# A two-layer graph block with attention: the output turned by a transfer, delta's masks by selects, two transposing transfers for the probabilities

**Trace summary.** One profiled execution on the slowest core, in us unless ns is written; L12 is line 12 of the kernel. 1 busy time (PEld: TensorE's weight loads), 2 busy tenths in 40 slices (PEclk: granted clock), 3 DMA queues, 4 the chain that ended last, 5 costly groups with the idle time before them and its releaser, 6 DMA issues.

```text
span 1273.9 us, 39770 instructions
## 1 busy us (share of the span) xinstructions
PE 1231.3 (97%) x14144; PEld 851.5 (67%) x14144; DVE 1165.7 (92%) x4490; ACT 955.5 (75%) x3982; POOL 515.6 (40%) x972
## 2 busy tenths in 40 slices
PE   5899999999999999999999999999999999999984
PEld 3567677677677677677677677677677677667753
DVE  3799999999999999999999999999999999999995
ACT  5567777777777777777777777777777777777785
POOL 3544344344344344344444434434434434434230
PEclk8999999999999999999999999999999999999997
DMA  9345555555655655655655655655555655654555
GB/s 268 96 83 103 125 107 116 121 112 114 124 109 113 129 103 114 127 110 110 125 113 109 127 106 115 124 110 114 122 117 109 122 115 111 122 113 99 103 101 100
DMA packets 420023, 148.52 MB, mean 117 GB/s; under 512 B 365808, under 2 KB 419824, under 8 KB 419824
## 3 DMA queue, kind: packets, MB, share of 16 engines
q1 hardware_dynamic: 418624, 144.20, 55.9%
q10 hardware_dynamic: 1200, 1.77, 0.4%
HBM read 45.22 MB, written 12.58 MB: 45 GB/s over the span
## 4 chain that ended last, share of the span: by engine, by line
PE 93%; ACT 3%; DVE 2%; DMA 1%; issue 1%; POOL 0%; SPq 0%; DVEq 0%; POOLq 0%
PE bank L281 43%; PE bank L298 15%; PE bank L290 7%; PE bank L313 7%; PE bank L314 6%; PE bank L307 5%; PE bank L330 3%; PE bank L321 3%; PE bank L337 2%; ACT probs L448 1%; PE bank L287 1%; PE bank L375 1%; DMA hT<-halves 1%; PE bank L363 1%; ACT w_hi L428 0%
## 5 line engine op out<-in xcount | busy, mean ns | idle before, releaser
L281 PE MATMUL bank<-w_hi,hT 128*128 128x384 f16 x2304 | 616.7, 328 | 0.6 <-ACT e_rows L568 0.6
L281 PE MATMUL bank<-w_lo,hT 128*128 128x384 f16 x1152 | 377.2, 327 | 0.0
L281 PEld LDWEIGHTS bank<-w_hi,hT 128*128 128x128 f16 x2304 | 226.2, 98 | 139.7 <-issue 3.3
L448 ACT ACTIVATE probs<-scores,s_nbias 128x128 f32<-128x128 f32 x768 | 296.1, 390 | 0.0
L860 POOL TENSOR_SCALAR adj_bias<-adj_in 128x128 f32<-128x128 f32 x64 | 50.9, 795 | 429.8 <-DVE s_max L621 429.6
L298 PE MATMUL bank<-hT,w_hi 128*128 128x128 f16 x2304 | 199.8, 219 | 1.3 <-DMA hT<-halves 1.0
L298 PE MATMUL bank<-hT,w_lo 128*128 128x128 f16 x1152 | 196.3, 219 | 0.0
L298 PEld LDWEIGHTS bank<-hT,w_hi 128*128 128x128 f16 x2304 | 179.5, 98 | 9.8 <-DMA hT<-halves 1.4
L621 DVE CUSTOM_DVE_ANT_0 scores<-bank,adj_bias 128x128 f32<-128x128 f32 x768 | 175.7, 284 | 1.0 <-PE bank L321 1.0
L281 PEld LDWEIGHTS bank<-w_lo,hT 128*128 128x128 f16 x1152 | 113.2, 98 | 57.2 <-issue 2.0
L448 ACT ACTIVATION_READ_ACCUMULATOR probs<-scores,s_nbias 128x1 f32 x768 | 146.0, 190 | 0.0
(11 more groups left out here) (124 smaller groups left out, 2971.3 us busy)
## 6 DMA issues: line engine op xcount, KB each, us to landing
x_in<-in_x SPq DMA_DIRECT2D x128, 192.0 KB, 2.6
adj_in<-in_adj SPq DMA_DIRECT2D x192, 64.0 KB, 2.0
out<-w_room SPq DMA_DIRECT2D x64, 192.0 KB, 2.3
probsT<-prob_halves SPq DMA_TRANSPOSE x256, 2.9
hT<-halves SPq DMA_TRANSPOSE x192, 2.6
w_room<-in_L_gnn_Wl ACTq DMA_DIRECT2D x1, 576.0 KB, 5.3
w_room<-in_L_gnn_Wr ACTq DMA_DIRECT2D x1, 576.0 KB, 7.2
w_room<-in_L_gnn_Ws ACTq DMA_DIRECT2D x1, 576.0 KB, 8.2
```

The source lines that it names most:

```text
L281: last = nc.tensor.matmul(dst[:, 0:D], h[:, a, k, :], w_part[b][:, n, k, :], start=(k == 0 and (a, b) == (HI, HI)), stop=(k == KT - 1 and ...
L448: last = nc.scalar.activation(probs[s][:, r, k, :], scores[s][:, r, k, :], ACT.Exp, bias=s_nbias[s][:, r, k:k + 1], scale=A_SCALE, accum_o ...
```

**Old kernel.**

- time, median of 3 runs: 1275.28 us (1275.12 to 1277.89)
- the profiled execution's own time, and its span: 1275.6 us, 1273.9 us
- granted clock of TensorE, mean: 0.989 of full speed
- TensorE busy with matmuls: 1231.3 us, 97%
- VectorE busy: 1165.7 us, 92%
- ScalarE busy: 955.5 us, 75%
- GpSimd busy: 515.6 us, 40%
- DMA engines, the one queue of the loop's transfers: 55.9%
- probabilities' transposing transfer (x256), issue to landing: 2.9 us
- ScalarE exponential of 128x128 (L448), its accumulator read: 390 ns, 190 ns
- GpSimd tensor_scalar of 128x128 (L860): 795 ns

**Computes.**

```
h = relu(layernorm(x))
for l in (0, 1):                                     # two graph layers
    u = h @ h.T / sqrt(384)
    delta = softmax(u) * adj
    attn = delta / (sum(delta, -1) + 1e-10)
    hl, hs, hr = h @ Wl[l].T + bl, h @ Ws[l].T + bs, h @ Wr[l].T + br
    ctx = (attn * upper) @ hl + diag(attn)[:, None] * hs + (attn * lower) @ hr
    h = relu(norm(ctx) * g + beta_l)
x = x + h
h = relu(layernorm(x))
q, k, v = h @ Wq + bq, h @ Wk + bk, h @ Wv + bv      # 12 heads of 32
s = where(adj > 0, q @ k.T / sqrt(32) + beta * adj, -9e15)
out = x + softmax(s) @ v
```

**Change tried.** The attention output leaves PSUM as two float16 halves (ScalarE makes the high one, VectorE the low one), one transposing transfer turns both, and VectorE adds them before the normalisation; the three transposes on TensorE are gone. Delta's transpose is copied out of PSUM by ScalarE and masked by two selects on GpSimd; the diagonal is kept by a select on GpSimd and summed by ScalarE. The probabilities of two groups of heads go through one transposing transfer, two per item. All engines run the steps' operations in another order, with other PSUM banks and stage offsets; the constant for the number of stages is 13 where it was 12. Below are the new parts and TensorE's new step (first-step waits cut).

```diff
-STAGES = 12
+STAGES = 13
...
-    diag_junk = [sb(f"diag_junk{i}", [128, S], BF16) for i in range(2)]
+    diag_only = [two(f"diag_only{i}", [128, S]) for i in range(2)]
...
-    oT = [b.rearrange("p (t n) -> p t n", t=KT) for b in late[0:2]]
-    att, y_out = late[2:4], late[4:6]
+
+    oT_half = [b.bitcast(F16).rearrange("p (a n) -> p a n", a=2) for b in late[0:2]]
+    o_half = [b.bitcast(F16).rearrange("p (a n) -> p a n", a=2) for b in late[2:4]]
+    y_out = late[4:6]
+    x_mid.append(late[6])
 
...
-            sp.dma_start_transpose(dst[:, r, :, :, :].rearrange("p a k n -> p (a k) n"),
-                                   src[:, r, :, :].rearrange("p a n -> p (a n)")).then_inc(landed, 16)
+            sp.dma_start_transpose(dst[:, r:r + 2, :, :, :].rearrange("p r a k n -> p (r a k) n"),
+                                   src[:, r:r + 2, :, :].rearrange("p r a n -> p (r a n)")).then_inc(landed, 16)
+
+        def transpose_out(dst, src, landed):
+            sp.dma_start_transpose(dst.rearrange("p a (k n) -> p (a k) n", k=KT), src.rearrange("p a n -> p (a n)")).then_inc(landed, 16)
...
+            if on[12]:
+                sp.wait_ge(oT_lo_made, n[12])
+                transpose_out(o_half[p[12]], oT_half[p[12]], o_landed[p[12]])
...
+            if on[11]:
+                sp.wait_ge(p_lo_made[3], n[11])
+                transpose_probs(probsT[p[11]], prob_halves[p[11]], 2, pT_landed[1][p[11]])
...
+            if on[11]:
+                sp.wait_ge(p_lo_made[1], n[11])
+                transpose_probs(probsT[p[11]], prob_halves[p[11]], 0, pT_landed[0][p[11]])
...
-        def transpose_out(dst, src, done):
-            for k in range(KT):
-                last = nc.tensor.transpose(dst[:, k * 128:(k + 1) * 128], src[:, k, :], ident[:, :])
-            last.then_inc(done, 1)
-
...
+            n, loads, p = counts(t, (4, 5, 7, 8, 10, 11, 12)), dma_counts(t, (3, 7, 10, 11)), slots(t)
+            if on[10]:
...
+                pe.wait_ge(hT_landed[2][p[10]], loads[10])
+                project_columns(bank[1], hT[2][p[10]], KW, k_done)
...
+                pe.wait_ge(proj_biased[1][LEFT], n[8])
+                project_columns(bank[2], hT[2][p[10]], QW, q_done)
             if on[5]:
...
+                pe.wait_ge(s_made[1], n[11])
+                project_rows(bank[5], hT[0][p[5]], RIGHT, proj_done[0][RIGHT])
+            if on[8]:
...
+                pe.wait_ge(dT_copied[1], n[8])
+                project_rows(bank[7], hT[1][p[8]], 3 + RIGHT, proj_done[1][RIGHT])
+            if on[4]:
...
+                pe.wait_ge(oT_lo_made, n[12])
+                project_rows(bank[4], hT[0][p[4]], LEFT, proj_done[0][LEFT])
+            if on[7]:
+                if not all(on):
+                    pe.wait_ge(dT_copied[0], n[5])
+                pe.wait_ge(hT_landed[1][p[7]], loads[7])
+                similarity(bank[0], hT[1][p[7]], u_done[1])
+            if on[10]:
+                if not all(on):
+                    pe.wait_ge(q_made, n[10])
+                pe.wait_ge(e_made[0], n[4])
+                pe.wait_ge(proj_biased[0][RIGHT], n[5])
+                scores_of([bank[6], bank[5], bank[2], bank[3]], qT[p[10]], kT[p[10]], s_done)
+            if on[8]:
+                pe.wait_ge(proj_biased[1][RIGHT], n[8])
+                pe.wait_ge(dT_made[1], n[8])
+                context(bank[7], deltaT[1][p[8]], proj[1][p[8]], ctx_done[1])
+            if on[11]:
...
+                if not all(on):
+                    pe.wait_ge(oT_lo_made, n[12])
+                pe.wait_ge(proj_biased[0][LEFT], n[4])
+                project_values(bank[4], hT[2][p[11]], v_done)
+            if on[5]:
+                if not all(on):
+                    pe.wait_ge(proj_biased[0][RIGHT], n[5])
+                    pe.wait_ge(dT_made[0], n[5])
+                context(bank[1], deltaT[0][p[5]], proj[0][p[5]], ctx_done[0])
+            if on[4]:
...
+                pe.wait_ge(s_made[3], n[10])
+                project_rows(bank[3], hT[0][p[4]], SELF, proj_done[0][SELF])
             if on[7]:
...
+                if not all(on):
+                    pe.wait_ge(s_made[2], n[10])
+                project_rows(bank[2], hT[1][p[7]], 3 + LEFT, proj_done[1][LEFT])
+            if on[4]:
...
+                if not all(on):
+                    pe.wait_ge(delta_made[0], n[4])
+                pe.wait_ge(e_made[1], n[7])
+                nc.tensor.transpose(bank[0][:, 0:S], delta[0][p[4]][:, :], ident[:, :]).then_inc(dT_done[0], 1)
             if on[3]:
+                pe.wait_ge(hT_landed[0][p[3]], loads[3])
+                pe.wait_ge(s_made[0], n[10])
+                similarity(bank[6], hT[0][p[3]], u_done[0])
+            if on[7]:
...
+                if not all(on):
+                    pe.wait_ge(s_made[3], n[10])
+                pe.wait_ge(proj_biased[0][SELF], n[4])
+                project_rows(bank[3], hT[1][p[7]], 3 + SELF, proj_done[1][SELF])
+            if on[11]:
+                pe.wait_ge(v_made, n[11])
+                pe.wait_ge(pT_landed[1][p[11]], loads[11])
+                pe.wait_ge(pT_landed[0][p[11]], loads[11])
+                apply_probs(bank[4], p[11], pv_done)
+            if on[7]:
+                if not all(on):
+                    pe.wait_ge(delta_made[1], n[7])
+                nc.tensor.transpose(bank[7][:, 0:S], delta[1][p[7]][:, :], ident[:, :]).then_inc(dT_done[1], 1)
...
+                act.wait_ge(dT_done[0], n[4])
+                nc.scalar.activation(deltaT[0][p[4]][:, 0, :], bank[0][:, 0:S], ACT.Copy).then_inc(dT_copied[0], 1)
...
+                act.wait_ge(diag_kept[0], n[4])
+                nc.scalar.activation(diag_only[0][p[4]][:, :], diag_only[0][p[4]][:, :], ACT.Copy, accum_out=diag[0][p[4]][:, :]).then_inc(diag_made[0], 1)
...
+                nc.scalar.activation(oT_half[p[11]][:, HI, :], bank[4][:, 0:D], ACT.Copy, scale=1.0 / (P_SCALE * W_SCALE)).then_inc(oT_hi_made, 1)
...
-        def take_diag(d, junk, dst, made):
-            nc.vector.tensor_tensor_reduce(out=junk[:, :], in0=d[:, :], in1=ident[:, :], scale=1.0, scalar=0.0,
-                                           op0=ALU.mult, op1=ALU.add, accum_out=dst[:, :]).then_inc(made, 1)
-
-        def mask_deltaT(b, dst, made):
-            both = b[:, 0:S].rearrange("p (o n) -> p o n", o=1).broadcast_to([128, 2, S])
-            nc.vector.tensor_tensor(dst[:, :, :], both, tri[:, :, :], ALU.mult).then_inc(made, 1)
...
-        def normalise_out(b, s, made):
-            nc.vector.tensor_tensor(
-                att[s][:, :].rearrange("p (h d) -> p h d", d=HD), b[:, 0:D].rearrange("p (h d) -> p h d", d=HD),
-                p_recip[s][:, :, :].rearrange("p k (r o) -> p (k r) o", o=1).broadcast_to([128, HEADS, HD]),
-                ALU.mult).then_inc(made, 1)
+        def normalise_out(y, s, made):
+            y = y.rearrange("p (h d) -> p h d", d=HD)
+            nc.vector.tensor_tensor(y, y, p_recip[s][:, :, :].rearrange("p k (r o) -> p (k r) o", o=1).broadcast_to([128, HEADS, HD]),
...
+                nc.vector.scalar_tensor_tensor(oT_half[p[10]][:, LO, :], bank[4][:, 0:D], 1.0 / (P_SCALE * W_SCALE), oT_half[p[10]][:, HI, :],
+                                               ALU.mult, ALU.subtract).then_inc(oT_lo_made, 1)
...
+                dve.wait_ge(o_landed[p[10]], loads[10])
+                dve.wait_ge(out_stored[p[12]], loads[12])
+                nc.vector.tensor_tensor(y_out[p[10]], o_half[p[10]][:, HI, :], o_half[p[10]][:, LO, :], ALU.add).then_inc(o_summed, 1)
...
+        def mask_deltaT(dT, made):
+            nc.gpsimd.affine_select(out=dT[:, 1, :], in_=dT[:, 0, :], compare_op=ALU.is_gt, fill=0.0, base=0,
+                                    pattern=[[1, 128]], channel_multiplier=-1)
+            nc.gpsimd.affine_select(out=dT[:, 0, :], in_=dT[:, 0, :], compare_op=ALU.is_gt, fill=0.0, base=0,
+                                    pattern=[[-1, 128]], channel_multiplier=1).then_inc(made, 1)
+
+        def keep_diag(d, dst, kept):
+            nc.gpsimd.affine_select(out=dst[:, :], in_=d[:, :], compare_op=ALU.is_equal, fill=0.0, base=0,
+                                    pattern=[[-1, 128]], channel_multiplier=1).then_inc(kept, 1)
...
```

More of the change, by code:

```diff
@@ L158, in slots @@
     def slots(t):
-        return [(t - k) % 2 for k in range(12)]
+        return [(t - k) % 2 for k in range(13)]
     def run_steps(eng, step):
@@ L234, in step @@
                 load_attention_constants()
[L235 to L242, removed]
+            if on[8]:
+                sp.dma_start(x_in[1][p[8]][:, :], rows_of(x, t - 8)).then_inc(x_loaded[1][p[8]], 16)
+            if on[11]:
+                sp.wait_ge(p_lo_made[3], n[11])
+                transpose_probs(probsT[p[11]], prob_halves[p[11]], 2, pT_landed[1][p[11]])
+            if on[9] and t >= 11:
+                sp.dma_start(adj_in[2][p[9]][:, :], rows_of(adj, t - 9)).then_inc(adj_loaded[2][p[9]], 16)
+            if on[11]:
+                sp.wait_ge(p_lo_made[1], n[11])
```

(126 more changed lines are left out.)

628 lines of the change are left out of this document (267 added, 361 removed).

**Effect.** Change in run time: -0.77%.

The changed kernel takes 1265.85 us (median of 4 runs, 1265.7 to 1267.38) beside 1275.51 us of the kernel before: a ratio of 0.9923, 95% interval [0.9906, 0.994]. It is 9.7 us faster.

The account below looks back on a forecast made before the run. TensorE was taken to bound the kernel: 64 items save 21 us at most, giving 1254 us; 5 to 9 us of fill and drain and waits of 0 to 0.05 us per step led to 1262 us, range 1250 to 1283.

Parts of the forecast that it names:

- the transposes to be worth 21 us at most: On TensorE, the output's three transposes hold 0.33 us per item; without them 64 items save 21 us at most.
- small waits for other engines: On TensorE in each step, as delta's mask passes ScalarE and GpSimd before the context matmul: 0 to 0.05 us.
- fill and drain: At the kernel's start and end, the 54 us not covered by 64 steps grow by 5 to 9 us.
- VectorE, ScalarE and GpSimd under TensorE: Work per step: VectorE some 17.5, ScalarE 16.5, GpSimd about 12 us, all below TensorE's new step of 18.7 us.
- The slower side: TensorE held 0.6 us per step by late masked delta or a late-freed PSUM bank: about 1299 us; chance of slower 0.17.

**Why the prediction was right, and where it was off.**

The main cause is what was forecast. TensorE sets the step, one per item (19.043 us before), and three float32 transposes of the attention output left it. They held it for 0.327 us in each of 64 steps. With them alone left out of the kernel before, the step fell from 19.043 to 18.717 us and the time from 1275.9 to 1257.0 us; with three transposes put back into the changed kernel, the time rose from 1265.85 to 1288.08 us. The measured gain is 9.7 us because the rest of the change gives back about 9 us of the 18.9: the changed kernel's span is 1263.9 us, that of the kernel before without the transposes 1255.0 us. The 8.9 us between them are 3.8 us more of TensorE's busy time and 5.1 us more of its idle time.

- The forecast held the transposes to be worth 21 us at most, and they were: 1231.3 - 1210.3 = 21.0 us of TensorE's busy time went with them alone. In the changed kernel 17.2 us went.
- The forecast let nothing else take from the step but small waits for other engines, 0 to 0.05 us each. This is the step that failed, in kind and in size. The changed step is 0.078 us longer than the 18.717 us had without the transposes, 5 us in 64 steps, and no wait is in it. It is the new neighbours on TensorE: layer 1's context stands right behind the scores and takes 1.394 us where it takes 1.290 behind a projection, and a transpose of delta stands behind the 32-column matmuls of the probabilities and takes 0.165 us where it took 0.11. These are 0.16 us; the kernel before had about 0.08 us of such gaps itself (0.056 of them at layer 0's context behind a similarity), and the difference is the 0.078. With this transpose moved one place ahead, behind a projection, the step fell by 0.043 us to 18.752.
- The trace shows what the gap is: behind a projection a weight load starts 0.16 us before its matmul, behind the short matmuls it starts with it, and a float32 load is the longer one (0.14 and 0.19 us beside 0.10 for float16; a float16 operand in the same place cost 0.010 us). No run changed the type alone. The Trainium skill, in "TensorE: Matmul & The Clock Gate", section "Weight-path perf modes — Fast Weight Load (FWL) and DoubleRow", says that the faster weight load has no win for float32; the 0.14 and 0.10 us of this trace agree in direction.
- The forecast put 5 to 9 us on fill and drain, and that held: what 64 steps don't cover of the span rose from 55.1 to 61.0 us, and TensorE's idle time by 7.2 us, 6.9 of them in the drain. The reason was half right. The way of the output behind the last matmul grew from 3.5 to 8.0 us, with a transposing transfer of 2.73 us in it; waits between the last matmuls grew by only 2.4 us, so the deeper pipeline was the smaller part.
- The forecast kept VectorE, ScalarE and GpSimd under TensorE, and they stayed there: 17.7, 15.8 and 10.3 us of work per step between 100 and 1157 us, where 17.5, 16.5 and about 12 were forecast. With VectorE's diagonals left out of the kernel before, the time stayed at 1275.88 us, so relief of VectorE was worth nothing by itself.
- The pairing of the probabilities' transfers had no term in the forecast. With four transfers in the changed kernel the step stayed at 18.796 us but the time was 1271.5 us: about 5 us of the net gain come from it, all in the drain.
- The slower side, a wait of 0.6 us per step, did not come. A smaller wait of its kind came with two blocks of the changed kernel moved, delta's transpose one place ahead and layer 1's context ahead of its similarity and the scores: TensorE waited 0.13 us per step for VectorE's bias and VectorE then 1.26 us for the similarity; the step was 18.89 us and the time 1283.15 us.

1262 us were forecast and 1265.85 measured. The longer step costs 5 us where 0 to 3 us were forecast for waits; that is most of the difference. Fill and drain stayed inside their 5 to 9 us only because the pairing of the transfers gave some 5 us back, for which the forecast had no term: that part is luck.

The Trainium skill, in "VectorE: DVE Perf Modes", section "Rules for kernel authors", would turn a 128x128 tile on TensorE where the result may go to PSUM, and on the DMA engines otherwise. By that rule the transposes would have stayed. Here the transfer takes far longer from issue to landing, 2.8 us, but it runs on engines that don't set the step, while the transposes' 0.327 us are TensorE's, which does; the measurement decides for the transfer.

**What to carry to other kernels.**

Where one engine has work under way all the time, count the distance from start to start on it, not mean durations: what leaves it is worth that distance times the steps, and here work added elsewhere cost the steady part nothing until two engines waited for each other in turn. When blocks change places, price the new neighbours too: a float32 operand right behind short matmuls cost 0.05 to 0.10 us here. A longer way for the output was paid once, at the end, and was hidden in every other step.

**What the runs showed of the hardware that was not expected.**

- A weight load could run ahead of its matmul only behind some neighbours. Behind a projection it started 0.16 us early in every step; behind matmuls on 32 rows or 32 columns of the array, and behind a wait for another engine, it started with its own matmul. A context's first matmul then took 0.104 us more, the transpose 0.055 us, a float16 matmul 0.010 us.
- A TensorE that counts as busy for all of a stretch can still wait. With delta's transpose and layer 1's context moved ahead in the changed kernel, it was busy for 1056.8 of 1057 us, though each step held a wait of about 0.13 us for VectorE: the recorded end of a matmul lies about 0.16 us behind the start of the next, and a shorter wait vanishes in it. The step's length shows it, and so does the idle time ahead of the weight load (0.35 us, ended by VectorE).
- 54 matmuls of 128x128 float16 with a weight load each took 3.015 us, 56 ns apiece, both before and after. The Trainium skill, in "TensorE: Matmul & The Clock Gate", section "Back-to-back issue gap", has about 81 ns for a sustained stream of this width and 56 ns for a gap by itself; the measurement decides, and it is the lower one.
- Within the steady part the step repeats to 0.01 us in the kernel before and in the changed one, so that differences of 0.04 us per step can be read from one trace where the times of whole runs can't resolve them.
